# Second layer's expert up product as three products of high and low parts

## What was changed

- The up product is made as high*high + high*low + low*high, on float32r operands: 12 matmuls a tile and not 4. ScalarE writes the high part of w1 (all 8 experts) and of each xT; VectorE writes the low part, w1 in its own place.
- ScalarE copies four experts' high parts in the routing stage and four at the start of `gated_tiles`. VectorE subtracts one expert in the routing stage, two before the first xT, five after the second xT and before it adds the bias of tile 0.
- The bias rows take the place of X. X's rows are not loaded whole in the routing stage; in the second phase SyncE loads 128 rows (128 KB) for each block, four ahead, and VectorE adds the scaled b2 to them there and not in the first phase.
- In the second phase the product of one gathered row with its share moves from VectorE to ScalarE. The gather ring lies in the place of w1. The identity is the one kept from before.

```diff
@@ routing @@
+        else:
+            spare = env["high"][0:LQ, EARLY:E]...      # routing's large masks lie here
-                sp.dma_start(env["X"][:, 0:FLAT, :], t["x_rows"].rearrange("(p i) d -> p i d", i=FLAT)
-                             ).then_inc(flat_loaded, 16)
...
                 nc.scalar.activation(pr[:], w[:], ACT.Exp).then_inc(act_done, 1)
+                for e in range(EARLY):                  # EARLY = 4
+                    nc.scalar.activation(env["high"][:, e], env["w1"][:, e], ACT.Copy).then_inc(high_ready, 1)
...
             tiles_and_experts()
+            if layer == 1:
+                for e in range(LISTED):                 # LISTED = 1
+                    dve.wait_ge(high_ready, e + 1)
+                    V_.tensor_tensor(env["low"][:, e], env["w1"][:, e], env["high"][:, e], ALU.subtract
+                                     ).then_inc(env["split"], 1)
+                dve.wait_ge(high_ready, EARLY)
@@ gated_tiles, sync @@
+            def load_x(b, p):
+                sp.dma_start(xr[p][:], t["x_rows"].rearrange("(p i) d -> p i d", i=FLAT)[:, bass.ds(b, 1), :].rearrange(
+                    "p o d -> p (o d)")).then_inc(xr_loaded[p], 16)
...
+            with sp.Fori(0, FLAT // DEEP - 1) as i:
                 for p in range(DEEP):
                     store_out(i * DEEP + p, p)
+                    load_x(i * DEEP + (p + DEEP), p)
@@ gated_tiles, tensor @@
                 for h in (1, 0):
-                    for c in range(DC):
-                        rhs = w1[:, bass.ds(e, 1), c, h * 512:(h + 1) * 512].rearrange("p o f -> p (o f)")
-                        last = nc.tensor.matmul(PH[:, p, h, :], xT[p][:, c, :], rhs, start=(c == 0), stop=(c == DC - 1))
+                    steps = [(c, x, w) for c in range(DC) for x, w in ((xTh, high), (xTh, low), (xTl, high))]
+                    for k, (c, x, w) in enumerate(steps):
+                        rhs = w[:, bass.ds(e, 1), c, h * 512:(h + 1) * 512].rearrange("p o f -> p (o f)")
+                        last = nc.tensor.matmul(PH[:, p, h, :], x[p][:, c, :], rhs,
+                                                start=(k == 0), stop=(k == len(steps) - 1))
@@ gated_tiles, scalar @@
+            def high_columns(j, p, first):
+                act.wait_ge(x_ps, j + 1)
+                if not first:
+                    act.wait_ge(h_ps, j - 1)
+                nc.scalar.activation(xTh[p][:].rearrange("p c q -> p (c q)"), PX[:, 0:D], ACT.Copy).then_inc(xT_high, 1)
+
+            for e in range(EARLY, E):
+                nc.scalar.activation(high[:, e], w1[:, e], ACT.Copy).then_inc(high_ready, 1)
+                if e == EARLY + 1:
+                    high_columns(0, 0, True)
+                    high_columns(1, 1, True)
+            high_columns(2, 0, False)
             sigmoid(0, True)
...
+            def shared(b, p, r):
+                act.wait_ge(g_loaded[p], r * 32 + 32)
+                nc.scalar.activation(GR[p][:, 1, :], GR[p][:, 1, :], ACT.Copy, scale=share1[:, bass.ds(b, 1)]
+                                     ).then_inc(part_ready, 1)
@@ gated_tiles, vector @@
             def columns(j, p, first):
-                dve.wait_ge(x_ps, j + 1)
+                dve.wait_ge(xT_high, j + 1)
...
-                V_.tensor_copy(xT[p][:].rearrange("p c q -> p (c q)"), PX[:, 0:D]).then_inc(xT_ready, 1)
+                V_.tensor_tensor(xTl[p][:].rearrange("p c q -> p (c q)"), PX[:, 0:D],
+                                 xTh[p][:].rearrange("p c q -> p (c q)"), ALU.subtract).then_inc(xT_ready, 1)
...
+            for e in range(LISTED, FIRST):              # FIRST = 3
+                split(e)
             dve.wait_ge(small_loaded, SMALL)
-            dve.wait_ge(env["second_loaded"], 16 * len(env["second"]))
             dve.wait_ge(ssum_ready, 1)
             columns(0, 0, True)
             columns(1, 1, True)
+            for e in range(FIRST, E):
+                split(e)
+            dve.wait_ge(env["second_loaded"], 16 * len(env["second"]))
...
             def total(b, p, r, far):
+                shifted(b, p, r)
                 dve.wait_ge(y_ps, b + 1)
```

More of the change, by code:

```diff
@@ L48 @@
 NTMAX = 64
+EARLY, LISTED = 4, 1
 KEPT = {"before": [LQ, LQ], "ones": [128, 128], "run": [128, E, NB], "pref": [LQ, E], "tile_no": [128, NTMAX],
@@ L1195, in routing @@
         row_b = sb("row_b", [LQ, NB], BF16)
-        rows_of = sb("rows_of", [LQ, 128, NB], BF16)
-        tiles_of = sb("tiles_of", [LQ, NT, NB], BF16)
         seqs = sb("seqs", [LQ, 2, NB], BF16)
-        in_row = [sb(f"in_row{k}", [LQ, 128, NB], BF16) for k in range(layer + 1)]
-        in_tile = [sb(f"in_tile{k}", [LQ, 3, NT, NB], BF16) for k in range(layer + 1)]
+        in_row = [sb("in_row0", [LQ, 128, NB], BF16)]
+        in_tile = [sb("in_tile0", [LQ, 3, NT, NB], BF16)]
+        if layer == 0:
+            rows_of = sb("rows_of", [LQ, 128, NB], BF16)
+            tiles_of = sb("tiles_of", [LQ, NT, NB], BF16)
+        else:
+            spare = env["high"][0:LQ, EARLY:E].rearrange("q e c f -> q (e c f)").bitcast(BF16)
+            ends = [0, 128 * NB, 128 * NB + NT * NB, 2 * 128 * NB + NT * NB, 2 * 128 * NB + 4 * NT * NB]
+            rows_of, tiles_of, row1, tile1 = (spare[:, a:z] for a, z in zip(ends, ends[1:]))
+            rows_of, row1 = (v.rearrange("q (r b) -> q r b", b=NB) for v in (rows_of, row1))
+            tiles_of = tiles_of.rearrange("q (j b) -> q j b", b=NB)
+            in_row.append(row1)
+            in_tile.append(tile1.rearrange("q (a j b) -> q a j b", a=3, b=NB))
         tok_f = sb("tok_f", [128, NT])
@@ L1221, in routing @@
         listed = sem("listed")
+        high_ready = sem("high_ready")
         consts = [(rows_of, t["rows_of"]), (tiles_of, t["tiles_of"][:, 0:NT]), (seqs, t["seqs"])]
@@ L1239, in _ @@
                     "k (p i) -> p k i", i=FLAT)).then_inc(flat_loaded, 16)
-                sp.wait_ge(flat_loaded, 32)
+                sp.wait_ge(flat_loaded, 16)
         @block.scalar
@@ L1620, in gated_tiles @@
     RING = 4
+    FIRST = 3
     tag = "g1_"
@@ L1628, in sem @@
             return stage_semaphore(nc, sems, tag + name)
-        w1, b1, X = env["w1"], env["second_buf"], env["X"]
-        ident = sb("ident", [128, 128])
+        w1, high, low, b1, ident = env["w1"], env["high"], env["low"], env["second_buf"], env["kept"]["ident"]
         wo = sb("wo", [128, G, D])
@@ L1637, in gated_tiles @@
         xs = [sb(f"xs{p}", [128, D]) for p in range(DEEP)]
-        xT = [sb(f"xT{p}", [128, DC, 128]) for p in range(2)]
+        xTh = [sb(f"xTh{p}", [128, DC, 128], F32R) for p in range(2)]
+        xTl = [sb(f"xTl{p}", [128, DC, 128], F32R) for p in range(2)]
         ab = sb("ab", [128, F])
@@ L1641, in gated_tiles @@
         hs = [sb(f"hs{p}", [128, GH]) for p in range(2)]
-        GR = [sb(f"GR{p}", [128, 2, GH]) for p in range(RING)]
-        part = sb("part", [128, GH])
+        GR = [w1[:, p, 0, :].rearrange("q (k f) -> q k f", k=2) for p in range(RING)]
         comb = [sb(f"comb{p}", [128, GH]) for p in range(2)]
+        xr = [sb(f"xr{p}", [128, D]) for p in range(DEEP)]
         gT = [sb(f"gT{p}", [128, G, 128]) for p in range(2)]
@@ L1656, in gated_tiles @@
         x_ps = sem("x_ps")
+        xT_high = sem("xT_high")
         xT_ready = sem("xT_ready")
+        high_ready = sem("high_ready")
+        xr_loaded = [sem(f"xr_loaded{p}") for p in range(DEEP)]
+        xr_ready = sem("xr_ready")
         h_ps = sem("h_ps")
@@ L1674, in gated_tiles @@
         dve_turns = sem("dve_turns")
-        small = [(ident, t["ident"]), (wo, t["wo"]), (b2, t["b2"].partition_broadcast(128))]
+        small = [(wo, t["wo"]), (b2, t["b2"].partition_broadcast(128))]
         SMALL = 16 * len(small)
@@ L1687, in store @@
                 sp.dma_start(t["gated"][bass.ds(j * 128, 128), :], hs[p][:]).then_inc(g_stored[p], 16)
+            def load_x(b, p):
+                sp.dma_start(xr[p][:], t["x_rows"].rearrange("(p i) d -> p i d", i=FLAT)[:, bass.ds(b, 1), :].rearrange(
+                    "p o d -> p (o d)")).then_inc(xr_loaded[p], 16)
             for dst, src in small:
                 sp.dma_start(dst[:], src).then_inc(small_loaded, 16)
+            for p in range(DEEP):
+                load_x(p, p)
             with sp.Fori(0, NT // 2) as i:
@@ L1699, in store_out @@
                     "p o d -> p (o d)"), y[p][:]).then_inc(y_stored[p], 16)
-            with sp.Fori(0, FLAT // DEEP) as i:
+            with sp.Fori(0, FLAT // DEEP - 1) as i:
                 for p in range(DEEP):
                     store_out(i * DEEP + p, p)
-            for b in range(FLAT // DEEP * DEEP, FLAT):
+                    load_x(i * DEEP + (p + DEEP), p)
+            for b in range((FLAT // DEEP - 1) * DEEP, FLAT):
                 store_out(b, b % DEEP)
+                if b + DEEP < FLAT:
+                    load_x(b + DEEP, b % DEEP)
             for p in range(DEEP):
@@ L1750, in rows, with up @@
                 last.then_inc(x_ps, 1)
```

(119 more changed lines are left out.)

## The computation

```python
gate_scores = softmax(einsum('btd,ed->bte', x, Wg))
topk_val, topk_idx = top_k(gate_scores, 2)
topk_val = topk_val / (topk_val.sum(-1) + EPS)
comb = (one_hot(topk_idx, E) * topk_val[..., None]).sum(-2)
for e in range(E):                       # E = 8
    h = einsum('btd,hd->bth', x, W1[e]) + b1[e]     # 256 -> 1024
    a, b = split(h, 2, axis=-1)
    g = a * sigmoid(b)
    out = out + (einsum('bth,dh->btd', g, Wo) + bo) * comb[..., e:e + 1]
x = x + out
```

## The kernel as it stood

| What | Value |
|---|---|
| Time, median of 3 | 1733.13 us |
| Profiled execution, its own time | 1733.51 us |
| Its span | 1731.7 us |
| Mean granted TensorE clock | 0.943 |
| PE busy over the span | 1533.1 us (89%) |
| DVE, ACT, POOL busy | 978.0, 801.9, 830.6 us |
| First tile's up product starts | 1438.40 us |
| Last of the gathers of the first phase's results may start | 1653.60 us |
| PE busy, 1480 to 1520 us | 40.00 of 40 us, granted clock 1.00 |
| PE, POOL, DMA in 1680 to 1700 us | 19.05 us, 15.12 us, share 0.87 |

### One profiled run, no edit

The page is one execution under the profiler, slowest core; times in us unless marked ns, Lnnn a source line. Parts: engine busy times, 40 slices in busy tenths (PEclk is TensorE's granted clock), DMA queues, the critical chain, the costliest instruction groups (busy, mean ns, idle before and its releaser), DMA issues. The chain is left out here.

```text
span 1731.7 us, 48630 instructions
## 1 busy us (share of the span) xinstructions
PE 1533.1 (89%) x16402; PEld 1147.1 (66%) x16403; DVE 978.0 (56%) x2199; ACT 801.9 (46%) x1568; POOL 830.6 (48%) x1145
## 2 busy tenths in 40 slices
PE   5999999999995499999589999999999648999968
PEld 4777777777773367676468888888888523444456
DVE  2666666666663322222236777777777565766655
ACT  3677777777763022222156666666666301111111
POOL 3566666666663111111146666676666303333265
PEclk8999999999997699999889999999999758999989
DMA  5111211110101511101212222221111053333266
GB/s 140 43 63 57 81 51 52 57 33 22 33 18 46 221 32 33 33 30 36 77 33 69 72 66 93 71 87 47 47 42 29 20 208 99 109 108 104 96 197 200
DMA packets 60003, 128.07 MB, mean 74 GB/s; under 512 B 10744, under 2 KB 32564, under 8 KB 56284
## 3 DMA queue, kind: packets, MB, share of 16 engines
q1 hardware_dynamic: 49620, 99.16, 17.5%
q0 software_dynamic: 10320, 28.07, 6.0%
HBM read 94.90 MB, written 32.29 MB: 73 GB/s over the span
## 5 line engine op out<-in xcount | busy, mean ns | idle before, releaser
L994 DVE TENSOR_REDUCE a_mx<-a_SM 100x2 bf16<-100x722 f32 x384 | 351.5, 915 | 214.8 <-PE a_SM L444 210.7
L719 ACT ACTIVATE a_Pr<-a_ST 120x1600 f32<-120x1600 f32 (+3 forms) x192 | 225.2, 1173 | 133.6 <-PE a_ST L476 133.0
L1759 PE MATMUL g_PH<-w,g_xT 128*128 x456 | 207.6, 599 | 0.0
L768 POOL TENSOR_TENSOR a_rstd<-a_ve,a_powers 100x1 f32<-100x1 f32 x192 | 118.9, 619 | 161.8 <-DVE a_ve L964 161.8
L444 PE MATMUL a_SM<-a_KT,a_QM 32*100 32x362 f32 x768 | 155.7, 401 | 44.7 <-DVE a_mx L994 40.1
L486 PE MATMUL a_M<-a_Pr,a_V 120*32 120x100 f32 (+3 forms) x4608 | 174.9, 255 | 0.0
L486 PEld LDWEIGHTS a_M<-a_Pr,a_V 120*32 120x32 f32 (+3 forms) x4608 | 134.7, 119 | 21.3 <-issue 12.5
L1759 PEld LDWEIGHTS g_PH<-w,g_xT 128*128 128x128 f32 x456 | 83.3, 193 | 83.9 <-issue 83.9
L842 POOL TENSOR_TENSOR a_cl<-a_ct,a_ch 128x724 fp32r<-128x724 f32 x64 | 111.4, 1740 | 46.4 <-DVE a_o L1036 43.7
L444 PEld LDWEIGHTS a_SM<-a_KT,a_QM 32*100 32x100 f32 x768 | 62.6, 159 | 102.2 <-DVE a_mx L994 76.0
L374 PE MATMUL a_M<-a_ch,a_wkh 128*128 128x362 f32 x256 | 99.6, 389 | 30.4 <-POOL a_cl L842 30.4
(11 more groups left out here) (202 smaller groups left out, 3555.6 us busy)
## 6 DMA issues: line engine op xcount, KB each, us to landing
w<-in_E_w SPq DMA_DIRECT2D x24, 1024.0 KB, 7.4
a_ct<-in_ctx SPq DMA_DIRECT2D x64, 362.0 KB, 3.1
gated_rows<-g_hs SPq DMA_DIRECT2D x57, 256.0 KB, 2.4
keep_rows<-a_keep SPq DMA_DIRECT2D x64, 100.0 KB
tile_rows<-e_y SPq DMA_DIRECT2D x32, 128.0 KB, 1.7
b_rows<-in_E_b SPq DMA_DIRECT2D x1, 4096.0 KB
x_rows<-X SPq DMA_DIRECT2D x32, 100.0 KB
X<-x_rows SPq DMA_DIRECT2D x1, 3200.0 KB
```

The source lines that it names most:

```text
L719: nc.scalar.activation(Pr[0:n, s, :].rearrange("p (r q) -> p r q", r=GROUPS), ST[0:n, :, 0:PER * LQ], ACT.Exp, scale=SCALE).then_inc(exp_d ...
L768: nc.gpsimd.tensor_tensor(rstd[k][:], ve[k][:].to_broadcast([LQ, n]), powers[:, 0:n], ALU.pow).then_inc(rstd_ready[k], 1)
L994: V_.tensor_reduce(pair, SM[0:LQ, :, 0:LK], AX_X, ALU.max).then_inc(max_done, 1)
L1759: last = nc.tensor.matmul(PH[:, p, h, :], xT[p][:, c, :], rhs, start=(c == 0), stop=(c == DC - 1))
```

## Expected

The prediction took TensorE to pace the tile loop and GpSimd's gathers the last phase. A loop gain of 43 us less 8 us at the start and 3 us in the last phase gave 32 us, so 1701 us, range 1684 to 1720 us.

## On the chip

The kernel now needs 1.6% less time.

The changed kernel took 1705.17 us (median of 4 runs, 1704.28 to 1710.93) beside 1734.37 us for the kernel before (median of 4). The ratio is 0.9838, with a 95% interval of 0.9813 to 0.9864: 1.6% faster, and the new median lies 4.2 us above the forecast of 1701 us.

A forecast was written before the change was run, and what follows sets the result against it.

The forecast's parts named there:

- TensorE sets the pace of the tile loop: Tile loop: TensorE never idles and VectorE waits 1.02 us a tile for it; its instruction returns after 3.66 us.
- The longer chain through ScalarE and VectorE: Tile loop after the change: PX, then ScalarE, then VectorE is longer but should just fit, so 2.9 us a tile.
- VectorE's four instructions of a tile: Tile loop: two bias adds, the low part and the product, about 2.4 us of VectorE's own work.
- A tile every 2.9 us, for a gain of 43 us: Tile loop: a tile estimated at 2.8 to 3.1 us, taken as 2.9 us; 57 x 0.76 = 43 us gained.
- The estimate for a product of 512 columns: Up product on TensorE: 0.21 to 0.24 us each, from 0.12 us for 256 in the attention; twelve take 2.6 to 2.9 us.
- Five subtractions before the bias of tile 0: Stage start: 11.5 us of VectorE work idles TensorE about 5 us, some tiles run at the lower clock; 8 us charged.
- The other three subtractions: Before the first xT: one hides under the listing matmuls, two fall where TensorE waits for small loads anyway; nothing charged.
- The last phase gets 3 us longer: Last phase, paced by GpSimd's gathers: 3.2 MB of X loads and ScalarE's share product ahead of the turned copy; 3 us charged.
- The sum: Whole kernel: loop gain less start and last-phase charges, 43 - 8 - 3 = 32 us, so 1701 us.

## Review

### Why the prediction was right in its direction and range, and which term was off

The main cause of the measured outcome is the shorter up product on TensorE, which sets the pace of the 57 tiles. The interval from tile to tile fell from 3.65 to 3.02 us, worth 57 x 0.63 = 36 us. With the float32 product put back, the low parts that it does not need left out, and all else of the change kept, the interval was 3.65 us again and the kernel took 1736.07 us, beside 1734.11 us for the kernel before on the same chip. Nothing else in the change gained time.

- **TensorE sets the pace of the tile loop.** Right, before and after. VectorE waited 1.0 us a tile for the product before (1.4 us in the tiles that shift no rows of X) and waits 0.8 us now. The longer chain through ScalarE and VectorE fits into 3.02 us, as was said. VectorE's four instructions of a tile add up to 2.5 us by the rows of before, where the forecast had 2.4 us, and it was busy for 2.24 us a tile. With bf16 operands the interval went down to 2.81 us, with VectorE still waiting 0.6 us.
- **A tile every 2.9 us, for a gain of 43 us.** This is the term that was mis-sized, by 7 us: 3.02 us a tile, 36 us. The estimate for a product of 512 columns was 0.21 to 0.24 us, worked out from 0.12 us for 256 columns in the attention. It measured 0.233 us, close to twice the attention's 0.12 us, and 2.9 us a tile needs 0.223 us, from the middle of the estimate (its lower end also gives 2.5 us for twelve products, not the 2.6 us that was written). 512 columns at the full 2.4 GHz would be 0.213 us, and these take longer: products of 256 columns, twice as many, took 0.116 us each and the interval was 3.07 us, where a fixed cost of 0.019 us a product would have made it 3.25 us, so the excess grows with the columns and is no fixed cost; the same number and size of matmuls with bf16 operands, the low part of the weights left out of the result, took 0.215 us each and 2.81 us a tile. Float32r operands cost 8% over bf16 at the high clock. The Trainium skill, "TensorE: Matmul & The Clock Gate", section "Back-to-back issue gap", has columns / 2.4 + 2.5 ns for a warm array, 215.8 ns for 512 columns. The run with bf16 operands agrees; the float32r products are 17 ns above it, and there the measurement decides.
- **Five subtractions before the bias of tile 0 idle TensorE for about 5 us, some tiles run at the lower clock, and the start costs 8 us.** Right. TensorE stood still for 6.3 us and then ran 3 us at a granted clock of 0.50. Without the five subtractions, and with the low part of the weights left out of the result, the tiles took 186.8 us and not 194.7 us: 7.9 us less. The other three subtractions were put at nothing, and that held within 0.4 us: the routing took 41.44 us before and after, and without the five the bias of tile 0 came 13.6 us after the stage's start, beside 13.2 us before.
- **The last phase gets 3 us longer, for the loads of X and the order on ScalarE.** Its size was near (2.0 us in the two profiles), and one of its two reasons wrong. Without the 21 later loads of X (2.75 MB) the last phase took 81.6 us and not less than 80.1 us, though the DMA share fell from 0.94 to 0.82 in the same stretch of 20 us: the loads showed no cost. The order on ScalarE is real: the first block's copy waited behind block 2's share product and came 3 us later. What it costs shows behind the last gather, for up to that one the phase took 64.7 us before and 64.6 us after: the rest took 13.4 us before, 15.5 us after, and 14.0 us with the share product back on VectorE, where the first copy came at its old time. So the order is worth about 1.5 of the 2 us, by one profile of each kernel.
- **The sum.** 43 - 8 - 3 = 32 us was forecast. In its profile the last stage gained 25.2 us: 27.3 us in the tiles less 2.0 us in the last phase. The 27.3 us are 35.0 us between the bias adds of the first and the last tile (204.4 to 169.4 us), less 7.8 us by which the first of them comes later. The medians differ by 29.2 us, and in the profiles the attention ahead, which the change leaves alone, happened to end 2.9 us earlier in the changed kernel; in six more kernels, each this one with one edit, it ended up to 6 us later than there. So the closeness to 1701 us is in part luck. The kernel without the later loads of X and the one with the share product back on VectorE, whose last stage took 276.3 and 274.3 us beside 274.9 us, took 1708.3 us each (the latter in its one run).

### What to carry to other kernels

A float32 matmul that paced a loop got cheaper as three float32r products (12 products at 0.233 us beside 8 records at 0.43 us, a fifth less), and the price was work for the other engines. It was paid where they had no slack: 7.9 us at the start, and about 1.5 us in the last phase. Five subtractions of 2.3 us in front of the first tile's bias cost a fifth of the gain, so a weight that is split on the chip is better split where TensorE has other work, or in the order in which the tiles need it; neither was run here for those five. When an operation is moved to another engine, look at what it then stands in front of: the share product took 0.72 us and held the copy behind it for 3 us, because it waits for a gather.

### What the runs showed of the hardware that was not expected

- At the high clock a float32r column takes 0.455 ns (0.233 us for 512), beside 0.420 ns for bf16 (0.215 us). At the low clock the excess is gone: while the granted clock was 0.50, the same float32r products started 0.43 us apart, as the timeline of the kernel after shows, and 512 columns at 1.2 GHz are 0.427 us.

```profile
1438.92 0.63 PE L1792 MATMUL g_PH<-w_high,g_xTh 128*128 x1
...
1439.35 0.63 PE L1792 MATMUL g_PH<-w_low,g_xTh 128*128 x1
```

- VectorE's subtractions from SBUF held GpSimd up. Timeline of the kernel after, while the two subtractions ahead of the first columns ran, and then the first gather behind them:

```profile
1428.93 4.49 DVE L1913 TENSOR_TENSOR w_low<-w,w_high 128x2048 fp32r<-128x2048 f32 x2
...
1429.83 2.33 POOL L1749 DMA_INDIRECT g_xs<-keep_rows,g_gidx  x1 [0.86 <-POOL g_gidx L1746]
1432.18 1.28 POOL L1746 COPY g_gidx<-toks 128x1 int32<-128x1 int32 x1
1434.30 0.98 POOL L1749 DMA_INDIRECT g_xs<-keep_rows,g_gidx  x1 [0.83 <-POOL g_gidx L1746]
```

  The issue of the first gather took 2.33 us and the copy of 128 indices 1.28 us; in the kernel with the float32 product put back, which makes no subtraction, the same two took 1.07 and 0.19 us. Here the copy ended with the second subtraction (1433.46 and 1433.42 us). The Trainium skill, "SBUF — State Buffer", section "Who interferes with whom", says that a VectorE instruction with two SBUF inputs contends with a GpSimd instruction that reads SBUF; these rows agree, and the gather, which reads its indices there, is held up too. It cost little here: the first product started 8.8 us after the stage's start with them and 8.1 us with no subtraction at all; in the kernel before it was 6.8 us.
